# First cross-attention of a two-layer Perceiver: another order in its prologue, and rough maxima by halves

## Chip, cores and metric

One core of one Trainium2 chip. The metric is device time in microseconds (us) of one execution, and where several runs are shown, their median. Engines are named PE or TensorE (matrix products), DVE or VectorE, ACT or ScalarE, POOL or GpSimd, SP or SyncE (here it only issues transfers). "PEld" is TensorE's weight load.

## The reference, cut to what matters

Two layers, each with cross-attention, self-attention and an expert layer, are added one after the other to x of 16 batches x 64 rows x 128. The change lies in the first of these six blocks, and there before its loop. That block is

```
x  = x + L0_xattn(layernorm(x), ctx_768)         # x: 16 x 64 x 128, ctx: 16 x 1601 x 96

q   = (layernorm(x) @ Wq) in 8 heads of 64
k,v = (ctx @ Wk), (ctx @ Wv) in 8 heads of 64
out = softmax(q k^T * 64 ** -0.5) v,  joined over heads
return out @ Wo + bo
```

## The kernel before

The block is `l0_stage`. Query and key weights are folded for each head (`fold_queries`: Wq and Wk of a head become one matrix `mq0` of 128 x 96), so that scores are u times ctx transposed, with u = layernorm(x) times `mq0`, scaled. Value and output weights are folded likewise (`fold_values`, into `nv0`). A batch has 64 rows times 8 heads = 512 columns of u (the tile `U`) against 1601 context rows, which run in 13 tiles of 128.

Scores are computed exactly enough from rounded parts: ctx transposed is split into a rounded high part (`split_T_high`, a cast on VectorE) and the rest (`split_T_low`, a subtraction on GpSimd, in two halves), u likewise (`split_u_high`, `split_u_low`), ctx too (`nat_high` on ScalarE, `split_nat_low` on GpSimd). Before the scores of a batch, rough scores from the high parts alone give a maximum for each of the 512 columns: four row tiles of 128, each four products into PSUM banks 0 to 3 (`rough`), and one maximum over 1602 columns by VectorE (`take_max`). `turn_max` turns the four columns of maxima into a row, `write_max` puts it, negated, into the last row of u's high part, and the scores then come out less their maximum.

The prologue works out what the first batch needs. Each engine has its own program, in a fixed order, and engines meet at semaphores:

- SyncE loads x, the identity, query and key weights, the first ctxT, the first ctx, value and output weights with the bias bo, the second ctx; then it loads the next ctxT when `split_T_low` is through with the one before.
- VectorE makes layernorm statistics, eight tiles of Y = normalised x, then `split_T_high` of the first batch, `split_u_high`, four `take_max` with X = X + bo between the third and the fourth, `write_max`, and both casts of the second batch.
- TensorE folds the queries, turns all eight Y tiles (`turn_rows`, into banks 6 and 7), makes u of the first 128 rows (`first_u`, 8 products of 2 records each), then in turn `rough` of a row tile and two of the eight `second_u` (the u of rows 128 to 511, one head each, into banks 4 and 5), then `fold_values`, `turn_max` and the first scores.
- ScalarE copies `mq0`, both halves of the turned rows (`m.xT`), scales and copies u (`scale_u`), casts the first ctx, scales the eight `second_u` products, copies `nv0`.
- GpSimd sets constants (`m.ones` is the third), computes the layernorm's root, `split_T_low` in two halves, `split_u_low`, and two of `split_nat_low`.

After the prologue `by_pair` runs over the 16 batches: scores three tiles ahead, two exponentials of each tile on ScalarE, the low parts of the probabilities by turns on VectorE and GpSimd, and three products of a tile with ctx; rough products and maxima of the next batch are laid in between. In it the order on VectorE begins with the low part of tile 0.

Of the kernel before, what the change touches and what calls it, by code (L numbers as in the profile page):

```python
# [12 lines left out]
ALU = mybir.AluOpType  # L13
# [3 lines left out]
P = 128  # L17
# [4 lines left out]
D = 128  # L22
# [160 lines left out]
def l0_stage(nc, m, dram, lead, project, angles):  # L183
# [47 lines left out]
    with ExitStack() as ctx:  # L231
# [10 lines left out]
        mx, ident_r = sb("mx", [P, 2, 4], F32R), sb("ident_r", [P, P], F32R)  # L242
        recip = sb("recip", [P, H])

# [19 lines left out]
        with nc.Block() as block:  # L264
            @block.sync
            def _(sp):
# [38 lines left out]

                rows_turned.wait(sp, 2)
                for dst, src in m.loads[m.n_first_loads:]:
# [23 lines left out]

            def turn_rows(pe):
                for t in range(PAIRS):
                    rows_normed.wait(pe, t + 1)
                    ins = nc.tensor.transpose(ps[:, OB + t // 4, (t % 4) * P:(t % 4 + 1) * P], m.Y[:, t, :], m.ident[:])
                    if t % 4 == 3:
                        ins.then_inc(rows_turned.sem, 1)
# [11 lines left out]
            def second_u(pe, h):  # L349

                pe.wait_ge(u_copied, h + 1 if h >= 2 else h + 1)
                if h == 2:
                    xT_ready.wait(pe, 2)
                bank = SB + h % 2
                nc.tensor.matmul(ps[0:DC, bank, 0:3 * P], m.mq0[:, h, 0:DC], m.xT[:, P:BANK], start=True, stop=True
                                 ).then_inc(u_made, 1)
# [7 lines left out]
            def rough(pe, b, j, r):  # L364

                if r == 0:
                    pe.wait_ge(ctxT_high, 2 * j + 2)
                    pe.wait_ge(u_high, j + 1)
                if not (isinstance(j, int) and j == 0 and r == 0):
                    pe.wait_ge(rough_used, 4 * j + r)  # L370
                if r == 0 and not (isinstance(j, int) and j == 0):
                    pe.wait_ge(maxrow_written, j)
                for c in range(4):

                    lo = c * BANK if c < 3 else 3 * BANK - 1
                    n = min(BANK, CTX - lo)
                    ins = nc.tensor.matmul(ps[:, MAXB + c, 0:n], Uh[0:DC, b, r * P:(r + 1) * P],  # L377
                                           cTh[0:DC, b, lo:lo + n], start=True, stop=True)
                ins.then_inc(rough_ready, 1)

            def turn_max(pe, b, j):

                pe.wait_ge(rough_used, 4 * j + 4)
                for r in range(4):
                    ins = nc.tensor.matmul(ps[0:1, MAXB, r * P:(r + 1) * P], mx[:, b, r:r + 1], ident_r[:],
                                           start=True, stop=True)
                ins.then_inc(maxrow_turned, 1)
# [68 lines left out]
            def _(pe):  # L456
                pe.sem_inc(probs_used, REUSE)
                pe.wait_ge(x_loaded, 32)
                fold_queries(pe)
                turn_rows(pe)  # L460
                first_u(pe)
                for r in range(4):
                    rough(pe, 0, 0, r)
                    second_u(pe, 2 * r)
                    second_u(pe, 2 * r + 1)
                fold_values(pe)
# [73 lines left out]
            def _(act):  # L540
                act.wait_ge(mq_made, 1)
                nc.scalar.copy(m.mq0[:, :, 0:DC], ps[:, 0:2, :].rearrange("p b (h d) -> p (b h) d", d=P)[:, :, 0:DC]
                               ).then_inc(mq_copied, 1)
                for h in range(2):
                    rows_turned.wait(act, h + 1)
                    nc.scalar.copy(m.xT[:, h * BANK:(h + 1) * BANK], ps[:, OB + h, :]).then_inc(xT_ready.sem, 1)
                for n in range(2):
                    scale_u(act, n)
                act.wait_ge(nat_loaded[0], 32)
                nc.scalar.copy(nh[:, 0, :, 0:DC], m.ctx_nat[:, 0, :, 0:DC]).then_inc(nat_high, 2)  # L550
# [85 lines left out]
            def take_max(dve, b, j, r):  # L636
                dve.wait_ge(rough_ready, 4 * j + r + 1)
                nc.vector.tensor_reduce(mx[:, b, r:r + 1],  # L638
# [63 lines left out]
            def _(dve):  # L702
# [13 lines left out]
                for t in range(PAIRS):  # L716
                    V.tensor_scalar(m.Y[:, t, :], m.X[:, t, :], mv[:, t, 0:1], rstd[:, t:t + 1], ALU.subtract, ALU.mult
                                    ).then_inc(rows_normed.sem, 1)
                split_T_high(dve, 0, 0)
                dve.wait_ge(u_copied, 2)  # L720
                split_u_high(dve, 0, 0)
                for r in range(4):
                    take_max(dve, 0, 0, r)
                    if r == 2:

                        dve.wait_ge(vo_loaded, 48)
                        V.tensor_tensor(m.X[:], m.X[:], m.bo0[:].unsqueeze(1).broadcast_to([P, PAIRS, D]), ALU.add
                                        ).then_inc(x_steps, 1)
                write_max(dve, 0, 0)
                split_u_high(dve, 1, 1)  # L730
                split_T_high(dve, 1, 1)
                by_pair(dve, dve_batch)
                for g in range(len(GROUPS)):
# [4 lines left out]
                norm_steps.close(chain.n)  # L738
    for tally, n in ((var_ready, 1), (rstd_ready, 1), (rows_normed, PAIRS), (rows_turned, 2), (xT_ready, 2)):
        tally.close(n)  # L740
# [2079 lines left out]
```

## Time and profile before

| what | value |
|---|---|
| median of 3 runs | 1158.5 us (1156.67 to 1159.36) |
| own time of the profiled execution | 1159.41 us |
| span of its instructions | 1157.6 us |
| TensorE busy | 1076.2 us, 93% of the span, 7099 products |
| VectorE busy | 786.3 us, 68% |
| GpSimd busy | 600.1 us, 52% |
| ScalarE busy | 567.7 us, 49% |
| mean granted clock of TensorE | 0.975 |

The profile is one execution. Its own time is 1.8 us longer than the span, which runs from the first to the last instruction. Times in the timeline are counted from the span's start. A line of the timeline gives start and duration in us, the engine, the line of the program, the operation, the tile written and the tiles read (with "l_" ahead of tiles of this block, "ps" for PSUM), their shapes, and how many instructions are merged into the line; in brackets stands how long the engine had been idle and what ended it. Matrix products of float32 operands show two records each, transposes one. The granted clock is a share of TensorE's full clock of 2.4 GHz: 0.5 is 1.2 GHz. A line by stretch gives, behind the stretch and its length, the busy time and the instructions of PE, PEld, DVE, ACT and POOL, then that clock, the DMA engines' busy share and GB/s. A line by group gives the total of busy us and the mean ns of one, then the idle time before them.

### The profile page before, as it was taken

The numbers are of one execution on the slowest core, as the hardware profiler recorded it, in microseconds if no ns is written. First come the engines' busy times: TensorE is split into PE (matmuls) and PEld (weight loads), VectorE is DVE, ScalarE is ACT, GpSimd is POOL, SyncE is SP. The second block draws the span as 40 slices with busy tenths as digits, with TensorE's granted clock in tenths as the row PEclk, the third lists the DMA queues.
The fourth block names the chain that finished last, engine by engine and source line by source line (L and its number), as shares of the span: only waits on it lengthen the run. The fifth ranks groups of instructions, "written<-read, shape, count | busy, mean of one in ns | idle before, by whom it ended". The sixth has DMA issues, their size and how long they took to land. (4 is left out here: it accounts for less than half of the span.)

```text
span 1157.6 us, 20662 instructions
## 1 busy us (share of the span) xinstructions
PE 1076.2 (93%) x7099; PEld 849.5 (73%) x7120; DVE 786.3 (68%) x1910; ACT 567.7 (49%) x988; POOL 600.1 (52%) x507
## 2 busy tenths in 40 slices
PE   6999999999999989799977999789999978999998
PEld 4667777777777757556655899668898965769897
DVE  5466787777867878499945799768888865841112
ACT  2577767777677635344442333354343413543431
POOL 5466776677767556257760144476565533521110
PEclk9999999999999999999987999899999979999999
DMA  6244231113112000222101233343354301001110
GB/s 139 43 124 107 59 68 42 42 42 85 42 42 44 1 0 1 52 53 66 44 2 43 61 85 85 86 114 87 90 128 99 96 1 57 1 1 38 38 36 18
DMA packets 115857, 65.56 MB, mean 57 GB/s; under 512 B 91356, under 2 KB 110920, under 8 KB 115784
## 3 DMA queue, kind: packets, MB, share of 16 engines
q1 hardware_dynamic: 115784, 64.62, 23.5%
q8 instruction: 42, 0.69, 0.3%
q14 instruction: 31, 0.25, 0.1%
HBM read 63.86 MB, written 0.52 MB: 56 GB/s over the span
## 5 line engine op out<-in xcount | busy, mean ns | idle before, releaser
L565 POOL TENSOR_TENSOR l_probs_low<-l_probs,l_probs_high 128x512 fp32r<-128x512 f32 x96 | 128.4, 1338 | 128.0 <-ACT l_probs L520 128.0
L519 ACT ACTIVATE l_probs_high<-ps 128x512 fp32r<-128x512 f32 (+1 forms) x208 | 124.8, 600 | 83.9 <-PE ps L400 82.6
L2571 DVE SCALAR_TENSOR_TENSOR X<-ps,gates,X 128x128 f32<-128x128 f32 x328 | 88.5, 342 | 112.7 <-PE ps L2442 112.5
L638 DVE TENSOR_REDUCE l_mx<-ps 128x1 fp32r<-128x1602 f32 x64 | 116.8, 1825 | 64.2 <-PE ps L377 64.2
L2499 ACT ACTIVATE e_hid<-ps,e_b 128x1024 f32<-128x1024 f32 x68 | 75.9, 1117 | 117.5 <-PE ps L2432 117.5
L2442 PEld LDWEIGHTS ps<-e_w,e_hid 128*128 128x128 f32 x1088 | 127.1, 194 | 7.5 <-issue 3.8
L2442 PE MATMUL ps<-e_w,e_hid 128*128 128x128 f32 x1088 | 128.8, 278 | 3.4 <-DVEq L2565 3.4
L666 DVE TENSOR_TENSOR l_probs_low<-l_probs,l_probs_high 128x512 fp32r<-128x512 f32 (+1 forms) x112 | 119.0, 1067 | 16.1 <-ACT l_probs L520 15.8
L520 ACT ACTIVATE l_probs<-ps 128x512 f32<-128x512 f32 (+1 forms) x208 | 123.9, 595 | 0.0
L1882 POOL TENSOR_TENSOR l_krec<-l_n,nhalf 128x26 f32<-128x26 f32 x16 | 71.6, 4477 | 65.5 <-DVE l_n L2198 65.4
L398 PE MATMUL ps<-l_u_high,l_ctxT_high 97*128 97x512 f32 (+1 forms) x208 | 89.1, 428 | 1.8 <-ACT l_probs L520 0.8
L2362 POOL CAST e_w_high<-e_w 128x128 fp32r<-128x128 f32 (+1 forms) x41 | 14.8, 362 | 146.2 <-issue 84.3
L446 PE MATMUL ps<-l_probs_low,l_ctx_high 128*97 128x512 f32 (+1 forms) x208 | 83.7, 402 | 3.3 <-DVE l_probs_low L666 2.1
L440 PE MATMUL ps<-l_probs_high,l_ctx_high 128*97 128x512 f32 (+1 forms) x208 | 85.4, 411 | 0.0
L400 PE MATMUL ps<-l_u_low,l_ctxT_high 97*128 97x512 f32 (+1 forms) x208 | 82.1, 395 | 0.0
L399 PE MATMUL ps<-l_u_high,l_ctxT_low 97*128 97x512 f32 (+1 forms) x208 | 82.0, 394 | 0.0
L441 PE MATMUL ps<-l_probs_high,l_ctx_low 128*97 128x512 f32 (+1 forms) x208 | 81.9, 394 | 0.0
L565 POOL TENSOR_TENSOR l_ctxT_low<-l_ctxT,l_ctxT_high 96x896 fp32r<-96x896 f32 (+1 forms) x32 | 62.8, 1965 | 3.2 <-DVE l_ctxT_high L634 3.2
L377 PE MATMUL ps<-l_ctxT_high,l_u_high 96*128 96x512 f32 (+1 forms) x256 | 58.1, 348 | 3.0 <-DVE l_mx L638 1.7
L377 PEld LDWEIGHTS ps<-l_ctxT_high,l_u_high 96*128 96x128 f32 x256 | 48.0, 189 | 16.6 <-DVE l_mx L638 3.6
L2430 PE MATMUL ps<-e_x_high,e_w_high 128*128 128x512 f32 x136 | 58.7, 431 | 0.9 <-issue 0.9
L1946 PE MATMUL ps<-l_probs,l_ctx 128*97 128x128 f32 x416 | 57.1, 295 | 2.4 <-DVE X L2248 1.4
(376 smaller groups left out, 2439.3 us busy)
## 6 DMA issues: line engine op xcount, KB each, us to landing
l_ctxT<-in_ctxT SPq DMA_DIRECT2D x32, 600.4 KB, 4.8
ctx_nat<-in_ctx SPq DMA_DIRECT2D x16, 576.0 KB
l_ctx<-in_ctx SPq DMA_DIRECT2D x16, 576.0 KB
wide_context<-in_ctx SPq DMA_DIRECT2D x9, 576.0 KB
e_w<-in_w SPq DMA_DIRECT2D x18, 256.0 KB, 3.1
e_w<-in_w SPq DMA_DIRECT2D x64, 64.0 KB, 2.0
e_context<-in_ctx SPq DMA_DIRECT2D x7, 576.0 KB
X<-in_x SPq DMA_DIRECT2D x1, 512.0 KB, 3.7
```

Of the source, the lines that this page charges most:

```text
L377: ins = nc.tensor.matmul(ps[:, MAXB + c, 0:n], Uh[0:DC, b, r * P:(r + 1) * P], cTh[0:DC, b, lo:lo + n], start=True, stop=True)
L398: nc.tensor.matmul(out, cTh[:, b, cols], Uh[:, b, :], start=True, stop=False)
L400: nc.tensor.matmul(out, cTh[:, b, cols], Ul[:, b, :], start=False, stop=True).then_inc(scores_ready, 1)
L440: nc.tensor.matmul(out, nh[0:r, b, k, :], ph[0:r, s, :], start=k == 0, stop=False)
L446: nc.tensor.matmul(out, nh[0:r, b, k, :], pl[0:r, s, :], start=False, stop=k == KT - 1).then_inc(probs_used, 1)
L519: nc.scalar.activation(ph[0:r, s, :], score, ACT.Exp).then_inc(probs_high, 1)
L520: nc.scalar.activation(probs[0:r, s, :], score, ACT.Exp).then_inc(exps_ready, 1)
L565: return nc.gpsimd.tensor_tensor(out, x, high, ALU.subtract)
L638: nc.vector.tensor_reduce(mx[:, b, r:r + 1], ps[:, MAXB:MAXB + 4, :].rearrange("p c n -> p (c n)")[:, 0:CTX + 1], axis=AX.X, op=ALU.max).t ...
L666: nc.vector.tensor_tensor(pl[0:r, s, :], probs[0:r, s, :], ph[0:r, s, :], ALU.subtract).then_inc(low_even, 1)
L2442: ins = nc.tensor.matmul(ps[:, 4 + 2 * (i % 2) + tile // 4, (tile % 4) * P:(tile % 4 + 1) * P], hid[:, i % 2, c, tile * P:(tile + 1) * P], ...
L2571: V.scalar_tensor_tensor(out=m.X[:, tile, :], in0=ps[:, bank + tile // 4, (tile % 4) * P:(tile % 4 + 1) * P], scalar=m.gates[:, tile, e:e ...
```

## The change

- TensorE begins with eight products of `m.ones` (1 row by 128 against 1 row by 256 columns) into bank 4, as soon as `m.ones` is set; nothing reads them.
- VectorE casts ctxT of the first batch (`split_T_high`) behind the first Y tile, ahead of the other seven. Before, it came behind all eight.
- TensorE turns the first Y tile alone, makes `first_u`, and then turns the other seven. ScalarE copies the first turned tile by itself, scales both blocks of u, and then copies tiles 1 to 3 and 4 to 7. SyncE's wait for turned rows counts three marks instead of two.
- The rough products of the first batch run in eight halves (`first_rough`): even ones fill banks 0 and 1 (1024 columns), odd ones 2 and 3 (578). A half waits only for the maximum taken two halves earlier. VectorE takes eight maxima into `half_mx` and one `max` of the two halves. One `second_u` stands behind each half from the second on. Semaphore counts of the later batches move by 5 or 4.
- X = X + bo moves behind `write_max` and both casts of the second batch.

```diff
-            def turn_rows(pe):
-                for t in range(PAIRS):
+            def turn_rows(pe, tiles):
+                for t in tiles:
                     rows_normed.wait(pe, t + 1)
                     ...
-                    if t % 4 == 3:
+                    if t in (0, 3, 7):
                         ins.then_inc(rows_turned.sem, 1)
...
             def second_u(pe, h):
+                if h == 0:
+                    xT_ready.wait(pe, 2)
                 if h == 2:
-                    xT_ready.wait(pe, 2)
+                    xT_ready.wait(pe, 3)
...
+            def first_rough(pe, i):
+                r, half = divmod(i, 2)
+                if i == 0:
+                    pe.wait_ge(ctxT_high, 2)
+                    pe.wait_ge(u_high, 1)
+                if i >= 2:
+                    pe.wait_ge(rough_used, i - 1)
+                for c in range(2 * half, 2 * half + 2):
+                    lo = c * BANK if c < 3 else 3 * BANK - 1
+                    n = min(BANK, CTX - lo)
+                    ins = nc.tensor.matmul(ps[:, MAXB + c, 0:n], Uh[0:DC, 0, r * P:(r + 1) * P],
+                                           cTh[0:DC, 0, lo:lo + n], start=True, stop=True)
+                ins.then_inc(rough_ready, 1)
...
             def _(pe):
                 pe.sem_inc(probs_used, REUSE)
+                pe.wait_ge(buffers_set, 3)
+                for _ in range(8):
+                    nc.tensor.matmul(ps[:, SB, 0:256], m.ones[0:1, 0:P], m.ones[0:1, 0:256], start=True, stop=True)
                 pe.wait_ge(x_loaded, 32)
                 fold_queries(pe)
-                turn_rows(pe)
+                turn_rows(pe, range(0, 1))
                 first_u(pe)
-                for r in range(4):
-                    rough(pe, 0, 0, r)
-                    second_u(pe, 2 * r)
-                    second_u(pe, 2 * r + 1)
+                turn_rows(pe, range(1, PAIRS))
+                for i in range(8):
+                    first_rough(pe, i)
+                    if i >= 1:
+                        second_u(pe, i - 1)
+                second_u(pe, 7)
                 fold_values(pe)
                 turn_max(pe, 0, 0)
...
-                for h in range(2):
-                    rows_turned.wait(act, h + 1)
-                    nc.scalar.copy(m.xT[:, h * BANK:(h + 1) * BANK], ps[:, OB + h, :]).then_inc(xT_ready.sem, 1)
+                def copy_rows(part, lo, hi):
+                    rows_turned.wait(act, part + 1)
+                    nc.scalar.copy(m.xT[:, lo * P:hi * P], ps[:, OB + lo // 4, lo % 4 * P:lo % 4 * P + (hi - lo) * P]
+                                   ).then_inc(xT_ready.sem, 1)
+                copy_rows(0, 0, 1)
                 for n in range(2):
                     scale_u(act, n)
+                copy_rows(1, 1, 4)
+                copy_rows(2, 4, 8)
...
                 for t in range(PAIRS):
                     V.tensor_scalar(m.Y[:, t, :], m.X[:, t, :], mv[:, t, 0:1], rstd[:, t:t + 1], ALU.subtract, ALU.mult
                                     ).then_inc(rows_normed.sem, 1)
-                split_T_high(dve, 0, 0)
+                    if t == 0:
+                        split_T_high(dve, 0, 0)
                 dve.wait_ge(u_copied, 2)
                 split_u_high(dve, 0, 0)
-                for r in range(4):
-                    take_max(dve, 0, 0, r)
-                    if r == 2:
-                        dve.wait_ge(vo_loaded, 48)
-                        V.tensor_tensor(m.X[:], m.X[:], m.bo0[:].unsqueeze(1).broadcast_to([P, PAIRS, D]), ALU.add
-                                        ).then_inc(x_steps, 1)
+                for i in range(8):
+                    dve.wait_ge(rough_ready, i + 1)
+                    r, half = divmod(i, 2)
+                    V.tensor_reduce(half_mx[:, r, half:half + 1],
+                                    ps[:, MAXB + 2 * half:MAXB + 2 * half + 2, :].rearrange("p c n -> p (c n)")[
+                                        :, 0:(2 * BANK, CTX + 1 - 2 * BANK)[half]],
+                                    axis=AX.X, op=ALU.max).then_inc(rough_used, 1)
+                dve.wait_ge(rough_used, 8)
+                V.tensor_tensor(mx[:, 0, :], half_mx[:, :, 0], half_mx[:, :, 1], ALU.max).then_inc(rough_used, 1)
                 write_max(dve, 0, 0)
                 split_u_high(dve, 1, 1)
                 split_T_high(dve, 1, 1)
+                dve.wait_ge(vo_loaded, 48)
+                V.tensor_tensor(m.X[:], m.X[:], m.bo0[:].unsqueeze(1).broadcast_to([P, PAIRS, D]), ALU.add
+                                ).then_inc(x_steps, 1)
                 by_pair(dve, dve_batch)
```

## Rows read from the trace of the kernel before

**Rows 1.** Stretches: us, busy PE PEld DVE ACT POOL, granted clock, DMA.
```profile
13.60:17.40 3.80, 3.78 (x17) 3.38 (x16) 0.00 (x0) 1.18 (x2) 3.35 (x2) 1.00 0.95 193
18.60:30.20 11.60, 9.35 (x32) 4.97 (x32) 8.40 (x5) 4.43 (x9) 4.22 (x3) 1.00 0.15 45
...
36.00:40.00 4.00, 3.98 (x18) 2.81 (x17) 1.94 (x2) 2.56 (x6) 3.43 (x3) 1.00 0.02 4
```

**Rows 2.** Timeline up to the first rough product: start, us, what; idle before.
```profile
8.17 3.70 PE L320 MATMUL ps<-wkT,wqT 64*128 64x96 f32 x16 [8.17 <-DMA wkT<-in_wkT]
10.06 2.14 DVE L717 TENSOR_SCALAR Y<-X,l_mv,l_rstd 128x128 f32<-128x128 f32 x8 [1.60 <-POOL l_rstd L618]
...
11.91 0.80 ACT L542 COPY mq<-ps 128x768 f32<-128x768 f32 x1 [9.87 <-PE ps L320]
12.12 0.98 DVE L634 CAST l_ctxT_high<-l_ctxT 96x1601 fp32r<-96x1601 f32 x1
...
13.24 3.71 POOL L565 TENSOR_TENSOR l_ctxT_low<-l_ctxT,l_ctxT_high 96x896 fp32r<-96x896 f32 x2 [3.22 <-DVE l_ctxT_high L634]
...
13.68 3.70 PE L344 MATMUL ps<-xT,mq 128*96 128x128 f32 x16
...
18.04 0.42 DVE L630 CAST l_u_high<-U 96x512 fp32r<-96x512 f32 x1 [4.94 <-ACT U L502]
...
18.61 0.98 PE L377 MATMUL ps<-l_ctxT_high,l_u_high 96*128 96x512 f32 x4 [1.23 <-DVE l_u_high L630]
```

**Rows 3.** Timeline from the first rough maximum to the first score product.
```profile
19.62 1.82 DVE L638 TENSOR_REDUCE l_mx<-ps 128x1 fp32r<-128x1602 f32 x1 [1.16 <-PE ps L377]
...
21.50 1.00 PE L377 MATMUL ps<-l_ctxT_high,l_u_high 96*128 96x512 f32 x4 [0.57 <-DVE l_mx L638]
...
22.33 1.51 PE L355 MATMUL ps<-xT,mq 128*96 128x384 f32 x4
...
30.35 1.96 PE L328 MATMUL ps<-wo,wvT 64*96 64x128 f32 x16 [0.67 <-ACT U L502]
...
33.45 0.47 PE L398 MATMUL ps<-l_u_high,l_ctxT_high 97*128 97x512 f32 x1 [0.82 <-issue]
```

**Rows 4.** Timeline of the memset of ones, and of two products of 256 columns.
```profile
0.86 0.52 POOL L603 MEMSET ones<- 1x512 f32 x1
...
742.93 1.01 PE L1997 MATMUL ps<-wkv,ln_x_b 96*1 96x256 f32 x2
```

**Rows 5.** Groups by line: a maximum and a copy out of PSUM.
```profile
L891 DVE TENSOR_REDUCE a_mx<-ps 128x8 f32<-128x512 f32 x32 | 22.0, 686 | 5.7 <-PE ps L962 5.3
...
L1083 ACT COPY a_oT<-ps 128x128 f32<-128x128 f32 x16 | 4.3, 268 | 28.1 <-PE ps L976 28.1
```

**Rows 6.** The first ctxT load: its issue, and us from issue to landing.
```profile
3.34 0.62 SPq L268 DMA_DIRECT2D l_ctxT<-in_ctxT  x1
...
l_ctxT<-in_ctxT SPq DMA_DIRECT2D x1, 600.4 KB, 7.1
```

**Rows 7.** Timeline late in the stage, GpSimd and VectorE side by side.
```profile
403.23 1.29 POOL L565 TENSOR_TENSOR l_probs_low<-l_probs,l_probs_high 128x512 fp32r<-128x512 f32 x1
403.29 1.31 DVE L784 TENSOR_SCALAR Y<-X,lead_mv,lead_rstd 128x128 f32<-128x128 f32 x1
```

**Rows 8.** Timeline: bias sum, first low part, the product that reads it.
```profile
27.20 1.21 DVE L727 TENSOR_TENSOR X<-X,bo 128x1024 f32<-128x1024 f32 x1
...
35.54 0.69 DVE L666 TENSOR_TENSOR l_probs_low<-l_probs,l_probs_high 128x512 fp32r<-128x512 f32 x1 [0.84 <-ACT l_probs L520]
...
38.62 0.40 PE L446 MATMUL ps<-l_probs_low,l_ctx_high 128*97 128x512 f32 x1
```

**Rows 9.** Timeline: TensorE behind two pauses; the first one's stretch.
```profile
478.01 0.33 PE L1004 MATMUL ps<-ident,Y 128*128 128x128 f32 x1 [2.60 <-POOL Y L1189]
...
478.00:481.80 3.80, 3.79 (x18) 2.91 (x19) 0.00 (x0) 0.70 (x3) 1.05 (x4) 0.56 0.00 0
...
633.06 3.75 PE L2442 MATMUL ps<-e_w,e_hid 128*128 128x128 f32 x16 [3.43 <-DVEq L2565]
```

More of the change, by code:

```diff
@@ L242, in l0_stage @@
         mx, ident_r = sb("mx", [P, 2, 4], F32R), sb("ident_r", [P, P], F32R)
-        recip = sb("recip", [P, H])
+        recip, half_mx = sb("recip", [P, H]), sb("half_mx", [P, 4, 2])
         on = m.mq0[0:DC + 1]
@@ L304, in _ @@
                     reload_nat(b, 2 + b)
-                rows_turned.wait(sp, 2)
+                rows_turned.wait(sp, 3)
                 for dst, src in m.loads[m.n_first_loads:]:
@@ L368, in rough @@
                     pe.wait_ge(u_high, j + 1)
-                if not (isinstance(j, int) and j == 0 and r == 0):
-                    pe.wait_ge(rough_used, 4 * j + r)
-                if r == 0 and not (isinstance(j, int) and j == 0):
+                pe.wait_ge(rough_used, 4 * j + r + 5)
+                if r == 0:
                     pe.wait_ge(maxrow_written, j)
@@ L379, in rough @@
                 ins.then_inc(rough_ready, 1)
+            def first_rough(pe, i):
[11 more added lines that the diff above has]
+                ins.then_inc(rough_ready, 1)
             def turn_max(pe, b, j):
-                pe.wait_ge(rough_used, 4 * j + 4)
+                pe.wait_ge(rough_used, 4 * j + 9)
                 for r in range(4):
@@ L636, in take_max @@
             def take_max(dve, b, j, r):
-                dve.wait_ge(rough_ready, 4 * j + r + 1)
+                dve.wait_ge(rough_ready, 4 * j + r + 5)
                 nc.vector.tensor_reduce(mx[:, b, r:r + 1],
@@ L738, in _ @@
                 norm_steps.close(chain.n)
-    for tally, n in ((var_ready, 1), (rstd_ready, 1), (rows_normed, PAIRS), (rows_turned, 2), (xT_ready, 2)):
+    for tally, n in ((var_ready, 1), (rstd_ready, 1), (rows_normed, PAIRS), (rows_turned, 3), (xT_ready, 3)):
         tally.close(n)
```

## The prediction

> **What bounds the kernel now.** I first read a table of busy time by stretch. From 36 us on TensorE works 3.98 of 4 us [rows 1]: the loop over batches is bound by the matrix engine and has fixed work, so whatever brings the loop forward is gained whole, and nothing else in the change is. In the prologue it is not so: between 18.60 and 30.20 us TensorE works 9.35 of 11.60 us and VectorE 8.40 [rows 1]; they take turns. Next comes the timeline, to see the chain. `fold_queries` starts when wkT lands (8.17) and takes 3.70; ScalarE copies mq (11.91 to 12.71) and then four turned tiles; `first_u` runs 13.68 to 17.38; the cast `split_u_high` stands at 18.04 and the first rough products at 18.61 [rows 2]. From there the chain is products, maximum over all 1602 columns (1.82), products again, once every 2.9 us (18.61, 21.50), four times; `fold_values` at 30.35, the turned maxima, and the first score product at 33.45 [rows 3]. That 33.45 is the number to move.
>
> One thing is read from durations: two blocks of 16 float32 records, `first_u` and `fold_values`, take 3.70 and 1.96 us [rows 2, 3], a ratio of 1.9. The granted-clock column says 1.00 for `first_u` [rows 1], but that is half pace, 1.2 instead of 2.4 GHz; the first products at full pace are the rough ones at 18.61.
>
> **The change part by part.** *Unused products.* Eight products of 1 row by 256 columns, 16 records, can start when `ones` is set, at 1.38 [rows 4]. Two records of 256 columns took 1.01 at half pace [rows 4], less a drain of about 0.2, so about 0.41 each: 16 last 6.5 and end near 7.9, before wkT at 8.17. With the drain in each they would end at 9.5. Delay of the fold: 0 to 1.3; I take 0, the sum without a doubled drain. Whether products of a single row raise the clock no row shows. Bounds: nothing, or full pace from 8.17. I take full pace: they stream columns without a pause, as `first_u` did (3.70 us of it) before the pace rose.
>
> *First tile ahead.* At full pace the fold's 16 records last 1.96: 8.17 to 10.13. mq copied 10.17 to 10.97 (0.80 [rows 2]); one turned tile copied, 0.27 by the 128x128 copy [rows 5], to 11.24, where the old order copied four. The first Y, at 10.06 plus 0.27, and its transpose are done by then. `first_u` 11.35 to 13.3; `split_u_high` comes 0.66 behind it (17.38 to 18.04): 13.97 to 14.39; rough products 0.15 later at 14.54, against 18.61. That is 4.1 us, were nothing else in the way.
>
> *The cast moved ahead of seven Y tiles.* This is the step that I think gives most of it back. `split_T_high` now stands behind the first Y; ctxT was issued at 3.34 and landed 7.1 later [rows 6], so it runs 10.44 to 11.42. Its end releases GpSimd, which starts `split_T_low` 0.14 later (13.10 to 13.24) and computes 3.71 us in two halves [rows 2]. In the old order VectorE had nothing to do meanwhile. Now seven Y tiles and `split_u_high` are queued there. What that does is seen late in the stage: a Y tile of the same form that started 0.06 us behind a GpSimd subtraction of 1.29 took 1.31, to just behind its end [rows 7], where eight Y tiles take 2.14 [rows 2], 0.27 each. So a Y waits for a running subtraction. I let one Y pass ahead of the first half and one between the halves; the first half (896 of 1601 columns) ends near 13.6, the second at 15.4, and five Y tiles end at 16.8 (5 x 0.27). `split_u_high` runs 16.7 to 17.1, the rough products start at **17.26**. The bounds are 14.54 (no wait) and 17.5 (no Y between the halves); I take the row. The Trainium skill, "SBUF — State Buffer", section "Who interferes with whom", says that VectorE and GpSimd share a port pair which the first to start holds for its whole instruction, with `tensor_scalar` and casts among those that can claim it. The trace agrees (1.31 against 0.27); by a rule of no contention the sum would start at 14.54.
>
> Behind the waiting Y on VectorE stands only `split_u_high`; TensorE waits for it behind seven transposes, ScalarE with the two copies of turned rows and the cast of ctx. The last copies end near 17.8 and the cast of ctx (1.3, at the mq copy's 0.80 for 768 columns) near 19.1, while the third second-u product, which waits for what ScalarE does next, is due near 20.5 (17.26 + 1.5 x 2.14): covered by 0.9 after its own scaling. SP's wait for three marks instead of two, and its next ctxT load behind `split_T_low` (15.4 instead of 16.95), come earlier than before; its data are wanted at 30. No cost.
>
> *Maxima by halves.* A maximum over 512 columns takes 0.69 [rows 5], one over 1602 takes 1.82 [rows 3]: 1.04 ns a column, so 1.22 for 1024 and 0.76 for the rest, 1.98 for a row tile instead of 1.82. In two bank pairs the products of one half run beside the maximum of the other. TensorE's own work for a row tile is 0.83 (21.50 to 22.33) for the rough products and 1.31 (1.51 less a drain of 0.2) for two second-u products [rows 3]: 2.14, more than VectorE's 1.98. So the pitch goes from 2.9 to 2.14, 8.56 for four. Before, the last second-u pair ended at 22.33 + 2 x 2.92 + 1.51 = 29.68, `fold_values` came 0.67 later and the scores 3.10 after it. Now: 8.56 + 0.2 + 0.67 + 3.10 = 12.5 from the first rough product to the scores, against 14.84. Combining the halves (128x4, at most a Y's 0.27) lies beside `fold_values`.
>
> *Bias sum behind.* 1.21 us [rows 8] go behind the second cast of ctxT: 33.45 + 0.42 + 0.98 + 1.21 = 36.06 on the old scale, so the first low part (35.54) is 0.5 late. Its reader is at 38.62 [rows 8], 2.4 after it ended; covered. Without that cover it would cost 0.5.
>
> *The clock in the new gap.* From 13.3 to 17.26 TensorE has seven transposes only. It fell to half behind shorter pauses: 2.60 idle, then a stretch granted 0.56; 3.43 idle, then 16 records in 3.75 [rows 9]. So I expect the clock to fall here. By those rows the dense work behind it runs at half for 3.4 us or more, of which half is lost: 1.7 to 2.5; I take 2.0. Bounds: 0, and 8.56 if the whole stage ran so. If the seven transposes are enough to hold the clock up, the 2.0 are saved.
>
> **Sum.** 17.26 + 12.5 = 29.8 at full pace, 31.8 with the loss: 1.7 us ahead of 33.45. The profiled execution's own time is 1159.41 (span 1157.6): 1157.7; the median of the runs, 1158.5, lies 0.9 below it, so 1156.8. One more choice: before's profile had full pace just as its rough products began, and an execution in which it rises later pays in the same stage, 0 to 2. I take 0.7 for the runs at large: **1156.1**.
>
> **Rivals.**
> *The Y tiles get through* (the lock does not bite, or they slip by between). Rough at 14.54, no gap, scores at 27.0: 6.4 ahead, and with the same 0.9 and 0.7 it is 1151.4. For: nothing but the short time a Y needs. Against: [rows 7]. Chance 0.16.
> *The unused products do not raise the clock.* Fold to 11.9, mq copied at 12.8, one tile at 13.1, `first_u` 13.2 to 16.9, seven transposes at half pace (0.23 each) to 18.5, rough at 18.6; the lock is then hidden. Scores at 31.1, or 33 if half pace reaches into the rough stage: 1156 to 1158, about 1157. For: no row shows it raised by one-row products; `fold_queries` (3.70) did not raise it. Chance 0.22.
> *Half pace through the rough stage* (slower). The gap drops the clock and the alternation of products and waits does not bring it back. With each of the four row tiles at 4.28 the scores come at 17.26 + 12.5 + 8.56 = 38.3, 4.9 late: 1159.41 + 4.9 - 0.9, about 1163. The point from which it decides is 3.7 us lost, or 7.4 us at half pace. For: the fall itself [rows 9]. Against: before's own rough stage, with pauses, kept full pace [rows 3]. Chance 0.10.
> *My forecast*: 0.52.
>
> **How the numbers follow.** 0.2% of this kernel is 2.3 us, about what a measurement can tell from no change. My forecast's 2.4 sits on that line: its loss of 1.7 to 2.5, its 0 to 2 for before's clock and one tile more or less at the lock put 0.30 above and 0.22 within. The open lock gives 0.16 faster. The unused-product rival gives 0.08 faster, 0.14 same. The long half pace gives 0.07 slower, 0.03 same. Faster 0.54, same 0.39, slower 0.07. The range runs from the open lock to the edge where half pace eats the gain: 1151.2 to 1159.2.
>
> **What would show it.** Right: the fold's 16 records near 2 us; Y tiles of over 1 us under `split_T_low`; rough products near 17.3 with TensorE idle before them; maxima of 1.22 and 0.76 at a pitch of 2.1, or twice that while at half pace; the bias sum between the casts and the first low part with no wait of TensorE behind it. Wrong: all Y tiles at 0.27 to 13.3, a fold of 3.7, or scores later than 33.4.

## The result, and the profile after

| | before | changed |
|---|---|---|
| median of 20 runs each, same chip, us | 1159.92 (1156.67 to 1161.90) | 1154.55 (1152.74 to 1159.66) |
| ratio, 95% interval | | 0.9966 [0.9955, 0.9978] |
| profiled execution, us (span) | 1159.41 (1157.6) | 1153.84 (1152.0) |
| first rough product / first score product, us | 18.61 / 33.45 | 18.49 / 31.83 |
| from first score product to the end, us | 1124.1 | 1120.2 |

The change gains 0.34%, some 3.9 us (0.0034 x 1159.9; the means of the runs are 1159.7 and 1155.8). The medians lie 5.4 us apart, because the changed kernel's runs fall in two groups, twelve from 1152.7 to 1155.8 us and eight from 1157.4 to 1159.7. Only 1.6 us of the gain (33.45 to 31.83) is to be seen where it was made. The timeline of the changed kernel up to the first rough product (start, us, engine, line, operation, tiles, in brackets the idle time before and what ended it) answers to [rows 2]:

```profile
1.43 7.19 PE L475 MATMUL ps<-ones 1*128 1x256 f32 x16 [1.43 <-POOL ones L627]
...
8.71 3.70 PE L320 MATMUL ps<-wkT,wqT 64*128 64x96 f32 x16
9.59 0.35 DVE L741 TENSOR_SCALAR Y<-X,l_mv,l_rstd 128x128 f32<-128x128 f32 x1 [1.60 <-POOL l_rstd L642]
...
11.17 0.99 DVE L658 CAST l_ctxT_high<-l_ctxT 96x1601 fp32r<-96x1601 f32 x1 [1.23 <-DMA l_ctxT<-in_ctxT]
...
12.08 5.04 DVE L741 TENSOR_SCALAR Y<-X,l_mv,l_rstd 128x128 f32<-128x128 f32 x7
12.30 3.71 POOL L589 TENSOR_TENSOR l_ctxT_low<-l_ctxT,l_ctxT_high 96x896 fp32r<-96x896 f32 x2 [2.75 <-DVE l_ctxT_high L658]
...
13.55 3.70 PE L344 MATMUL ps<-xT,mq 128*96 128x128 f32 x16 [0.75 <-ACT xT L566]
...
17.92 0.42 DVE L654 CAST l_u_high<-U 96x512 fp32r<-96x512 f32 x1 [0.81 <-ACT U L522]
...
18.49 1.36 PE L392 MATMUL ps<-l_ctxT_high,l_u_high 96*128 96x512 f32 x4
```

Taken singly, two of the seven Y tiles, and the second half of GpSimd's subtraction:

```profile
12.33 2.13 DVE L741 TENSOR_SCALAR Y<-X,l_mv,l_rstd 128x128 f32<-128x128 f32 x1
...
14.34 1.68 POOL L589 TENSOR_TENSOR l_ctxT_low<-l_ctxT,l_ctxT_high 96x705 fp32r<-96x705 f32 x1
...
14.38 1.71 DVE L741 TENSOR_SCALAR Y<-X,l_mv,l_rstd 128x128 f32<-128x128 f32 x1
```

Three things stand here. The unused products keep TensorE busy for 7.19 us, and the fold behind them still takes 3.70: they did not raise the clock. The seven Y tiles take 5.04 us beside GpSimd's subtraction, where eight took 2.14 [rows 2]: one tile is held until the first half ends (12.33 to 14.46), one until the second does (14.38 to 16.09), and the others queue behind them. And that costs nothing, because TensorE, at half pace, is in `first_u` until 17.25; VectorE stands idle for 0.81 us before the cast. So the rough products begin at 18.49, only 0.12 us earlier than before.

The timeline of the changed kernel from there to the first scores, answering to [rows 3, 8]:

```profile
19.62 1.89 DVE L750 TENSOR_REDUCE l_half_mx<-ps 128x1 f32<-128x1024 f32 x2 [1.27 <-PE ps L392]
...
20.89 0.73 PE L392 MATMUL ps<-l_ctxT_high,l_u_high 96*128 96x512 f32 x2 [0.35 <-DVE l_half_mx L750]
...
22.94 0.77 PE L392 MATMUL ps<-l_ctxT_high,l_u_high 96*128 96x512 f32 x2
...
28.73 1.96 PE L328 MATMUL ps<-wo,wvT 64*96 64x128 f32 x16 [0.67 <-ACT U L522]
...
31.83 0.47 PE L413 MATMUL ps<-l_u_high,l_ctxT_high 97*128 97x512 f32 x1 [0.82 <-issue]
...
33.01 1.21 DVE L760 TENSOR_TENSOR X<-X,bo 128x1024 f32<-128x1024 f32 x1
...
34.14 0.68 DVE L690 TENSOR_TENSOR l_probs_low<-l_probs,l_probs_high 128x512 fp32r<-128x512 f32 x1
...
36.99 0.39 PE L461 MATMUL ps<-l_probs_low,l_ctx_high 128*97 128x512 f32 x1
```

The busy time of the changed kernel in the stretch of [rows 1], PE first:

```profile
18.60:30.20 11.60, 10.58 (x47) 6.76 (x47) 7.73 (x9) 5.62 (x10) 4.19 (x3) 1.00 0.10 26
```

Here is the gain: a row tile every 2.05 us (20.89, 22.94) instead of 2.9, TensorE busy for 10.58 us of the stretch instead of 9.35, and the scores at 31.83.

### The profile page after: what moved, and what is told of

Its sections match the earlier page's. It is cut to its first block and busy times, and to the rows that moved or that the text cites. A ratio compares the mean times of both kernels' runs of the same rounds, so it can differ in the third digit from the quotient of the medians.

```text
span 1152.0 us, 20701 instructions
## 1 busy us (share of the span) xinstructions
PE 1081.3 (94%) x7115; PEld 852.5 (74%) x7136; DVE 789.9 (69%) x1915; ACT 568.5 (49%) x989; POOL 599.9 (52%) x507
## 5 line engine op out<-in xcount | busy, mean ns | idle before, releaser
L662 DVE TENSOR_REDUCE l_mx<-ps 128x1 fp32r<-128x1602 f32 x60 | 109.5, 1825 | 60.6 <-PE ps L378 60.6
L413 PEld LDWEIGHTS ps<-l_u_high,l_ctxT_high 97*128 97x128 f32 (+1 forms) x208 | 38.3, 184 | 22.7 <-ACT l_probs L540 10.5
L1976 PEld LDWEIGHTS ps<-l_probs,l_ctx 128*97 128x97 f32 x416 | 52.3, 178 | 3.0 <-issue 3.0
```

Of the source, the lines that this page charges most:

```text
L413: nc.tensor.matmul(out, cTh[:, b, cols], Uh[:, b, :], start=True, stop=False)
L662: nc.vector.tensor_reduce(mx[:, b, r:r + 1], ps[:, MAXB:MAXB + 4, :].rearrange("p c n -> p (c n)")[:, 0:CTX + 1], axis=AX.X, op=ALU.max).t ...
L1976: ins = nc.tensor.matmul(ps[0:DC + 1, OB, 0:P], nat[:, j % BUFS, k, :], probs[:, j % 2, k, :], start=k == 0, stop=k == FULL)
```

## The experiments

Three questions were open: whether the unused products, the order or the halves bring the gain (e1, e2, e4, e5, e9); whether a microsecond of the prologue is a microsecond of the time (e6); and where the rest of the 3.9 us comes from (e10 to e13). e7 and e8 try for more.

Twelve runs; "score" is the start of the first score product in the profile, "clock" the granted clock averaged over the runs. Each ratio is against runs of the kernel before on the same chip (median 1159.0 beside e1 to e5, 1158.1 beside e6 to e9, 1159.6 beside e10; their clock 0.972, 0.972 and 0.971).

| kernel | median, us | ratio, interval | clock | rough | score |
|---|---|---|---|---|---|
| changed | 1154.6 | 0.9966 [0.9955, 0.9978] | 0.975 | 18.49 | 31.83 |
| e1 no unused products | 1153.8 | 0.9967 [0.9952, 0.9982] | 0.975 | 18.97 | 32.33 |
| e2 unused products of 128 rows | 1154.7 | 0.9972 [0.9958, 0.9986] | 0.971 | 16.86 | 32.31 |
| e4 e2, cast behind all Y tiles | 1154.6 | 0.9966 [0.9950, 0.9982] | 0.971 | 16.94 | 29.89 |
| e5 halves and bias sum alone | 1154.5 | 0.9969 [0.9955, 0.9982] | 0.974 | 17.79 | 30.75 |
| e6 scores delayed | 1156.8 | 0.9980 [0.9968, 0.9993] | 0.975 | 18.37 | 32.54 |
| e7 e4, GpSimd waits | 1152.8 | 0.9946 [0.9927, 0.9964] | 0.974 | 15.41 | 28.35 |
| e8 e7, pause filled | 1151.5 | 0.9935 [0.9916, 0.9953] | 0.975 | 14.60 | 27.55 |
| e9 e5, bias sum between | 1154.9 | 0.9971 [0.9955, 0.9987] | 0.974 | 18.19 | 32.75 |
| e10 e8 with whole maxima | 1156.6 | 0.9963 [0.9945, 0.9982] | 0.972 | 14.99 | 29.83 |

**e1: the changed kernel without the unused products.**

```diff
-                pe.wait_ge(buffers_set, 3)
-                for _ in range(8):
-                    nc.tensor.matmul(ps[:, SB, 0:256], m.ones[0:1, 0:P], m.ones[0:1, 0:256], start=True, stop=True)
```

> The changed kernel without its eight unused products. Theory (products of a single row do not raise TensorE's clock; the gain comes from the maxima by halves): the fold of the queries still takes 3.7 us and begins up to 0.5 us sooner, as nothing stands ahead of it; rough products at 18.0 to 18.5, first scores at 31.3 to 31.8; the time is that of the changed kernel or up to 0.5 us less, 4 to 4.5 us below before. Rival (the unused products help, in the fold or by an earlier rise of the clock behind it): scores at 32.5 or later, and 1 us or more slower than the changed kernel.

0.9967 against 0.9966: the one-row products are worth nothing that the runs can show. The fold takes 3.70 with and without them. The rough products start at 18.97 and the scores at 32.33, later than expected (18.0 to 18.5, 31.3 to 31.8), because the fold waited for wkT until 9.20. Where the fold waits for this load, it starts between 7.79 (e9) and 9.20, so the two columns of starts carry more than a microsecond of the load's scatter; the time from rough products to scores doesn't.

**e2: the same products over 128 rows**, so that the array's rows are all fed (the operand is a slot of `probs`, set to ones by VectorE; nobody reads the products).

```diff
+        full, full_set = probs[:, 4, 0:256], m.sem("l0_full_set")
...
-                    nc.tensor.matmul(ps[:, SB, 0:256], m.ones[0:1, 0:P], m.ones[0:1, 0:256], start=True, stop=True)
+                    nc.tensor.matmul(ps[:, SB, 0:256], full[:, 0:P], full, start=True, stop=True)
```

> The changed kernel with the eight unused products over 128 rows instead of one (a tile that is set to ones; nothing reads the products). Theory (the row count is what kept the clock down): the fold takes about 2.0 us and first_u about 2.0, first_u ends near 13.3 to 13.8; then the wait of VectorE's seven Y tiles for GpSimd's subtractions stands bare: first rough products at 17.0 to 17.8 behind an idle TensorE, scores at 29.6 to 31.8, 0 to 2 us below the changed kernel. Rival (products that nobody reads do not raise the clock, or the fold is not limited by it): fold 3.7, scores at 31.8 as in the changed kernel.

The timeline of e2:

```profile
1.21 6.24 PE L476 MATMUL ps<-l_probs 128*128 128x256 f32 x16 [1.21 <-DVE l_probs L729]
...
8.38 1.99 PE L321 MATMUL ps<-wkT,wqT 64*128 64x96 f32 x16 [0.93 <-DMA wkT<-in_wkT]
...
11.34 5.04 DVE L743 TENSOR_SCALAR Y<-X,l_mv,l_rstd 128x128 f32<-128x128 f32 x7
11.52 1.96 PE L345 MATMUL ps<-xT,mq 128*96 128x128 f32 x16 [0.89 <-ACT xT L567]
11.57 3.71 POOL L590 TENSOR_TENSOR l_ctxT_low<-l_ctxT,l_ctxT_high 96x896 fp32r<-96x896 f32 x2 [1.95 <-DVE l_ctxT_high L659]
...
15.41 1.40 PE L336 MATMUL ps<-ident,Y 128*128 128x128 f32 x5 [1.30 <-DVE Y L743]
...
16.86 1.67 PE L393 MATMUL ps<-l_ctxT_high,l_u_high 96*128 96x512 f32 x4
...
32.31 0.47 PE L414 MATMUL ps<-l_u_high,l_ctxT_high 97*128 97x512 f32 x1 [0.82 <-issue]
```

Busy time of PE, PEld, DVE, ACT and POOL, granted clock, DMA share and GB/s in two stretches of e2:

```profile
13.50:16.80 3.30, 1.80 (x7) 0.83 (x6) 3.22 (x7) 1.07 (x2) 1.77 (x2) 0.97 1.24 240
16.80:23.40 6.60, 6.55 (x16) 4.21 (x15) 3.88 (x4) 2.69 (x4) 4.25 (x3) 0.50 0.30 83
```

This is the forecast's path: the fold at full pace (1.99), then the Y tiles hold TensorE up (it waits 1.30 us for one), and behind that gap, in which TensorE works 1.80 of 3.30 us, it runs at 0.50 for 6.60 us. That the gap is what brings the clock down is read from the order of events alone. What the full pace brought, the fall takes back: rough products 1.6 us earlier than in the changed kernel, scores 0.5 later, beyond the expected 29.6 to 31.8, and the ratio is no better (0.9972 against 0.9966).

**e4: e2, and the cast of ctxT back behind all eight Y tiles.**

```diff
-                    if t == 0:
-                        split_T_high(dve, 0, 0)
+                split_T_high(dve, 0, 0)
```

> As the kernel with unused products over 128 rows, and in addition the cast of ctxT goes back behind all eight Y tiles. Theory (GpSimd's subtractions, released by that cast, hold up the Y tiles): the Y tiles take 2.1 us and end near 11.7 to 12, only the cast of u can still wait for one subtraction; rough products at 14.5 to 15.8, scores at 27 to 28.5, 3 to 5 us below the changed kernel, 7 to 9 below before. Rival (the Y tiles were slow for another reason, or TensorE's own chain sets the start): rough products no earlier than with the cast ahead, no gain over that kernel.

The timeline of e4, VectorE and GpSimd:

```profile
9.60 2.14 DVE L743 TENSOR_SCALAR Y<-X,l_mv,l_rstd 128x128 f32<-128x128 f32 x8 [1.60 <-POOL l_rstd L643]
...
12.79 3.72 POOL L590 TENSOR_TENSOR l_ctxT_low<-l_ctxT,l_ctxT_high 96x896 fp32r<-96x896 f32 x2 [3.22 <-DVE l_ctxT_high L659]
...
15.27 1.52 DVE L655 CAST l_u_high<-U 96x512 fp32r<-96x512 f32 x1 [2.63 <-ACT U L523]
```

The Y tiles are at 0.27 again; now the cast of u meets the subtraction and takes 1.52 instead of 0.42. The lock moved to the next VectorE operation. `first_u` was at half pace for most of its time (3.50 us). Scores at 27 to 28.5 and 3 to 5 us less time were expected. The scores came at 29.89, 1.9 us ahead of the changed kernel's, and the ratio did not move.

**e5: the kernel before with the halves and the bias sum alone**; no unused products, the old order of tiles and cast.

> The kernel before with only the rough maxima by halves (with one second-u product behind each half) and the bias sum moved behind the casts; the order of rows, of the casts and no unused products as before. Theory (the gain in the prologue comes from the halves alone): rough products at 18.6, pitch 2.1 instead of 2.9, scores at 31.0 to 32.0, within 0.5 us of the changed kernel, about 3.5 to 4.5 below before if the changed kernel's whole gain comes from here, 1.5 to 2.5 if the rest came from elsewhere. Rival (the order of the rows carries the gain): scores at 33 or later, less than 1 us below before.

0.9969 [0.9955, 0.9982], as the whole change: the halves, with the bias sum behind, are enough for its gain. The new order without them was not run; in three profiles of the changed kernel its rough products start at 18.49, 18.58 and 18.23, against 18.61 and 18.87 in two of before. The timeline of e5:

```profile
17.79 0.97 PE L390 MATMUL ps<-l_ctxT_high,l_u_high 96*128 96x512 f32 x4 [1.23 <-DVE l_u_high L644]
...
27.64 1.96 PE L328 MATMUL ps<-wo,wvT 64*96 64x128 f32 x16 [0.67 <-ACT U L516]
...
30.75 0.47 PE L411 MATMUL ps<-l_u_high,l_ctxT_high 97*128 97x512 f32 x1 [0.82 <-issue]
```

From the first rough product to the scores 12.96 us at full pace, against 14.84 before. The early 17.79 is not the halves' doing: `first_u` took 2.52 us here, the clock rising within it, instead of 3.70.

**e6: the changed kernel with its first scores put off** by three unused products.

```diff
                 turn_max(pe, 0, 0)
+                for _ in range(3):
+                    nc.tensor.matmul(ps[0:DC, SB, :], m.mq0[:, 0, 0:DC], m.xT[:, 0:BANK], start=True, stop=True)
```

> The changed kernel with three more products that nobody reads (96 by 512 columns, float32) between the turned maxima and the first scores: they put about 2.6 us of TensorE's time there, of which 0.8 fall into a wait that is there anyway, so the first score comes about 1.7 us later and all else is as in the changed kernel. Theory (the prologue's shift is added to a time that is otherwise the same): mean time 1.5 to 2 us above the changed kernel's 1155.8, mean granted clock as there (0.975). Rival (how often the clock falls in the later stages hangs on when the loop starts, and that is where over 2 us of the gain came from): the mean granted clock moves by 0.002 or more and the time by another amount, as far as before's 1158.8 or back below the changed kernel.

From `fold_values` to the scores it is 4.32 us instead of 3.10: the delay was 1.2, less than intended. By the ratios it cost 1.6 us (0.0014 x 1159), with intervals that overlap. That the loop takes over what the prologue gains agrees with this; part of the gain stays with the scores nearly where they were before.

**e7 and e8: e4, with GpSimd's low part held back until u is cast (e7), and two more 128-row products in TensorE's pause ahead of `first_u` (e8).**

```diff
                 rstd_ready.wait(pool, 1)
+                pool.wait_ge(u_high, 1)
                 for half in range(2):
                     split_T_low(pool, 0, 0, half)
...
                 turn_rows(pe, range(0, 1))
+                for _ in range(2):
+                    nc.tensor.matmul(ps[:, SB, 0:256], full[:, 0:P], full, start=True, stop=True)
                 first_u(pe)
```

> As the kernel with full-row unused products and the cast of ctxT behind all Y tiles, and in addition GpSimd's subtractions for ctxT wait until the cast of u is through, so that nothing of VectorE waits for them. Theory (the cast of u waited 1.1 us for them): that cast takes 0.42 again; first rough products at 15.6 to 15.9 if the clock still falls in the gap ahead of first_u, at 14.2 to 14.6 if not; scores at 27 to 28.8 against 29.9, and 1 to 2.5 us less in the mean at the same granted clock. Rival (the subtractions are wanted sooner than the scores): scores no earlier, a wait of the score products for the low parts.

> As the kernel in which the subtractions wait, with two more full-row unused products between the first turned tile and first_u, where TensorE waits for ScalarE's copies. Theory (the pause and the half-row fold let the clock fall there): the clock stays up until the rough stage, first_u takes 2.0, rough products at 14.0 to 14.6, scores at 26.9 to 27.6: about 5 us ahead of the changed kernel in the prologue, 3 to 5 less in time. Rival (the gain ahead of the loop is lost again later): scores that early, but a time within 1 us of the changed kernel's.

The timeline of e8:

```profile
8.27 1.99 PE L321 MATMUL ps<-wkT,wqT 64*128 64x96 f32 x16 [0.52 <-DMA wkT<-in_wkT]
...
11.43 1.95 PE L345 MATMUL ps<-xT,mq 128*96 128x128 f32 x16
...
14.03 0.42 DVE L658 CAST l_u_high<-U 96x512 fp32r<-96x512 f32 x1 [1.01 <-ACT U L525]
...
14.59 3.75 POOL L592 TENSOR_TENSOR l_ctxT_low<-l_ctxT,l_ctxT_high 96x896 fp32r<-96x896 f32 x2 [4.63 <-DVE l_u_high L658]
14.60 0.97 PE L393 MATMUL ps<-l_ctxT_high,l_u_high 96*128 96x512 f32 x4 [0.47 <-DVE l_u_high L658]
...
27.55 0.76 PE L414 MATMUL ps<-l_u_high,l_ctxT_high 97*128 97x512 f32 x1 [0.82 <-issue]
28.11 0.63 PE L415 MATMUL ps<-l_u_high,l_ctxT_low 97*128 97x512 f32 x1
```

With the clock up and no lock, the rough products start at 14.60, where the forecast's sum without the lock had them (14.54), and the scores at 27.55. By its ratio e8 is the fastest version run, 0.9935 [0.9916, 0.9953], ahead of both kernels; e7's interval overlaps it, and each has six runs. Some of it is given back at once: the products of 0.40 us take 0.63 here, at half pace.

**e9: e5 with the bias sum left in the rough stage**, behind the sixth half.

> The kernel before with the maxima by halves alone, and the bias sum left between the maxima (behind the sixth half) instead of behind the casts. Theory (TensorE sets the pitch by halves, with about 0.2 us to spare a row tile on VectorE): the 1.21 us of the sum delay the last maxima by about 1, the scores by 0 to 0.6, because fold_values stands between; time within 0.6 us of halves alone with the sum moved. Rival (the sum sits on the path): scores 1.2 later than with the sum moved.

0.9971 against 0.9969: where the bias sum stands can't be told from the time. The trace tells more. From rough products to scores it is 14.56 us, 1.6 more than in e5, but not by the sum, which runs at 26.47: from the rough products of the sixth half to `fold_values` it is 4.83 us (24.81 to 29.64) against 4.82 in e5. The 1.6 are lost ahead of it, where the clock fell after it had been up for the first rough products (0.97 at 18.19):

```profile
20.21 1.22 PE L390 MATMUL ps<-l_ctxT_high,l_u_high 96*128 96x512 f32 x2 [0.35 <-DVE l_half_mx L739]
...
20.20:23.60 3.40, 3.39 (x7) 2.17 (x8) 2.21 (x3) 0.67 (x2) 2.23 (x2) 0.50 0.03 9
```

**e10: e8 with whole maxima**, the bias sum again behind the third.

> The head of e8 (full rows on TensorE, GpSimd's low part behind the scaled u) with whole maxima and the bias sum behind the third maximum, as in the kernel before. Rough products should start near 14.6 as in e8; with 14.84 us from there to the scores, as before, these start near 29.4 instead of 27.55, 4.0 earlier than before's 33.45. Theory A, that the halves raise the mean granted clock because TensorE stands for less time in the rough stage: the clock stays near before's 0.9717, and the time is 1158.4 - 4.0, near 1154.4. Theory B, that the higher mean clock comes with the place of the later stages in time and not from the halves: the clock is near 0.9745, and the time is some 2 us lower, near 1152.4. A rival to both, that whole maxima lose nothing because something behind the first scores waits anyway: 1151.5, as e8.

The timeline of e10:

```profile
14.99 0.97 PE L380 MATMUL ps<-l_ctxT_high,l_u_high 96*128 96x512 f32 x4 [0.47 <-DVE l_u_high L644]
...
17.88 1.00 PE L380 MATMUL ps<-l_ctxT_high,l_u_high 96*128 96x512 f32 x4 [0.58 <-DVE l_mx L652]
...
29.83 0.63 PE L401 MATMUL ps<-l_u_high,l_ctxT_high 97*128 97x512 f32 x1 [0.82 <-issue]
```

14.84 us from rough to scores, as before. By the ratios whole maxima cost 3.2 us against e8 (0.0028 x 1159); between the profiles' stretches it is 1.9. The gain over before, 4.3 us, and a clock of 0.972 lie nearer to theory A (4.0, 0.9717) than to B (6.0, 0.9745). But e4, which has the halves, has the same clock (0.971) and ratio (0.9966 against 0.9963) with its scores at nearly the same place (29.89 against 29.83): the halves by themselves do not bring the higher clock, as A has it.

**e11, e12, e13: the kernels before and after once more, for further profiles.**

> The kernel before, unchanged, for a second profile. Theory A (half pace in the rough stage): its records of the granted clock show TensorE at 1.2 GHz for a stretch between 18.6 and 33.4, where the first profile shows none, and the first score comes later than 33.45 by a microsecond or more. Theory B: the stretch up to the first score is again at full pace, first score within 0.5 us of 33.45, and the half pace that the changed kernel does not have lies behind 900 us, in the low part products, where the first profile has 17.0 us of it against 6.8.

> The changed kernel, unchanged, for a second profile. If the half pace behind 900 us hangs on the program, the stretch 900 to 1060 shows a granted clock of 0.98 again (before: 0.95 in both profiles); if it is chance from execution to execution, 0.95 can appear, and the execution is then 2 to 3 us longer than 1153.8. Up to the first score everything as in the first profile: fold 3.70, seven Y tiles near 5.04, rough products within 0.5 of 18.5, scores within 0.5 of 31.8.

> The same for a third profile: as for the second; three profiles with 0.98 in the stretch from 900 to 1060 would speak for the program, one with 0.95 for chance.

They took 1159.7, 1157.4 and 1158.0 us; a run of before beside e12 and e13 took 1156.5. The stretch behind 900 us, with the granted clock third from the end, in the first profile of before (e11 has the same 0.95):

```profile
900.00:1060.00 160.00, 146.50 (x924) 118.25 (x931) 95.22 (x254) 65.55 (x121) 60.32 (x69) 0.95 0.10 27
```

In the first profile of the changed kernel, with two VectorE operations of later stages on either side of it:

```profile
884.07 2.06 DVE L2240 TENSOR_TENSOR l_s<-ps,l_krec 128x1024 f32<-128x1024 f32 x2 [0.56 <-PE ps L1957]
...
1085.95 2.16 DVE L2601 SCALAR_TENSOR_TENSOR X<-ps,gates,X 128x128 f32<-128x128 f32 x8 [16.43 <-PE ps L2472]
...
900.00:1060.00 160.00, 146.09 (x957) 118.55 (x963) 93.44 (x252) 64.91 (x119) 59.97 (x68) 0.98 0.10 26
```

In e12, the same three lines:

```profile
884.06 2.07 DVE L2240 TENSOR_TENSOR l_s<-ps,l_krec 128x1024 f32<-128x1024 f32 x2 [0.56 <-PE ps L1957]
...
1089.51 2.16 DVE L2601 SCALAR_TENSOR_TENSOR X<-ps,gates,X 128x128 f32<-128x128 f32 x8 [16.43 <-PE ps L2472]
...
900.00:1060.00 160.00, 146.44 (x925) 118.36 (x931) 93.42 (x252) 64.71 (x119) 59.91 (x68) 0.95 0.10 26
```

In e13, with some early microseconds of the loop ahead of it:

```profile
33.80:40.60 6.80, 6.80 (x18) 4.75 (x18) 3.56 (x3) 2.59 (x5) 5.63 (x4) 0.50 0.00 0
900.00:1060.00 160.00, 146.07 (x952) 118.31 (x958) 96.80 (x257) 66.45 (x123) 62.24 (x70) 0.98 0.11 29
```

The prologue repeats: scores at 33.71 in e11, at 31.80 in e12 and 31.18 in e13, with the seven Y tiles at 5.04 and 5.03. What lies behind it doesn't. From the first score to the end it is 1124.1 and 1124.2 us in before, 1120.2, 1123.8 and 1125.1 in the changed kernel. One and the same program has 0.98 or 0.95 behind 900 us: the changed kernel's first profile and e12 have their scores 0.03 us apart and stand alike at 884.07 and 884.06, and at the later operation e12 is 3.56 us behind. The first profile of before has these two operations at 886.09 and 1091.47, 205.38 apart as e12's 205.45, where the changed kernel's first profile has 201.88. So of the 5.5 us that the first two profiles differ by there, 2.0 arise ahead of 884 us, and 3.5 in a stretch that takes the longer value in one execution of the changed kernel too; they can't be put down to the change. e13 loses elsewhere: it has 0.98 behind 900 us, and half pace from 33.8 to 40.6.

All three profiles with whole maxima (before, e10, e11) have 0.95 behind 900 us, and two of the eleven with halves (e4, e12). Whether the change makes it rarer, or fourteen profiles are too few, is not shown. Theory A's place for the loss, the rough stage, finds no support in before: e11's rough products take 0.97 to 1.00 us for four, full pace, as in the first profile.

## Why the prediction came out as it did

The time lies in its range, 1.5 us under the forecast, and the direction held. The way there was another: the kernel took the path of the rival in which the unused products do not raise the clock (rough products at 18.49 where the rival had 18.6, scores at 31.83 where it had 31.1 to 33). That the scores stand where the forecast put them is luck.

- *The loop takes over what the prologue gains*: in the main, as far as e6 and e8 can show (1.2 us later, about 1.6 slower; 5.9 earlier in the profile, 7.5 faster). But e4 has its scores 1.9 us ahead of the changed kernel's at the same ratio, and what lies behind the first score took 1120.2 to 1125.1 us in three executions of one program: a gain of two microseconds is carried on, and can be hidden by this scatter.
- *Unused products, "full pace from 8.17"*: **failed.** One-row products left TensorE at 1.2 GHz; the fold took 3.70, not 1.96, and stood behind them until 8.71 (the delay of 0.54 lies inside its bounds). e2 shows what was missing: 6.24 us of the same products over 128 rows raise it, 7.19 over one do not. The reason given, that they stream columns without a pause, was not enough; the rival had a chance of 0.22.
- *First tile ahead*: its worth was overrated with it. From the fold's start to the rough products it is 9.78 us, 10.44 before: 0.66, of which the fold's delay takes 0.54.
- *The lock*: shown, in the changed kernel (5.04 for seven tiles), in e2 (rough products at 16.86, forecast 17.26) and in e4 (1.52). The forecast's order of waits gives 5.4 us (11.42 to 16.8) where the seven tiles took 5.04; the one that began 0.03 behind a subtraction of 2.07 took 2.13. The Trainium skill, "SBUF — State Buffer", section "Who interferes with whom", says that the engine that comes second is blocked for the other's whole instruction; the trace agrees. But in the changed kernel the lock ends 0.8 us before the cast that waits for the slower `first_u` (17.12 to 17.92), so it cost nothing.
- *The clock in the gap*, 2.0 us: not in the changed kernel, whose clock had not yet risen. In e2 it is there: 15.45 us from rough to scores instead of 12.95, 2.5 lost, the upper end of the 1.7 to 2.5. e9 lost 1.6 to a fall in the same stage without that gap ahead of it.
- *Halves*: held. The pitch was 2.05 to 2.09 (forecast 2.14), and 12.95 us from rough to scores at full pace (e4, e5, e8) where 12.5 were forecast; nearly all of the missing 0.45 is the second-u products, which now run half a row tile behind: in e5 the last of them ends 9.18 us after the first rough product, where the forecast had 8.76.
- *Bias sum*: no cost. The reader of the first low part comes 2.2 us after the low part's end (34.82 to 36.99).
- *The sum*: scores at 31.8 forecast, 31.83 measured, by terms that cancel: the start 1.2 us late, the loss of 2.0 to the clock not there. Forecast 17.26 + 12.5 + 2.0; measured 18.49 + 12.95 + 0.39, the last being the first rough products, still partly at half pace (1.36 instead of 0.97).
- *The 0.7 for a late rise of before's clock*: not borne out as a term. Neither profile of before shows half pace in its rough stage. e9, which reaches that stage in before's order, does, at a cost of 1.6 us, so such executions exist; how often before has them is open. The runs gained 3.9 us where 2.4 were forecast; the scores explain 2.0 (mean of two profiles of before, 33.58, of three after, 31.60). Over the runs the changed kernel also has the higher granted clock, 0.975 against 0.972, and so have e1 and e5 to e9, but not e2, e4 and e10. Between the first profiles of the two kernels the further difference lies behind 884 us, in stages that the change doesn't touch and where e12 and e4 (halves) show the same 0.95 as before. Why the runs of most versions with halves have the higher mean clock stays open.

## What to carry to other kernels

Before products are spent on raising the clock, look at whether the block behind them gets shorter: here the one-row products did nothing, and the clock that 128-row ones raised showed in the time only once GpSimd's subtraction no longer stood in front of the cast of u (e2 0.9972 and e4 0.9966, e7 0.9946). An operation that releases GpSimd early can hold up what is queued on VectorE, as the seven Y tiles here: hold GpSimd back until the critical cast is through (e7), rather than move the cast about. And splitting a maximum into halves over two bank pairs pays although VectorE works longer (1.89 instead of 1.82), since the products of one half run beside the maximum of the other.

## What the runs showed of the hardware

- 7.19 us of products over one row leave TensorE at half pace (fold 3.70); 6.24 us over 128 rows raise it (fold 1.99).
- A Y tile that starts just behind a GpSimd subtraction lasts until just behind its end (2.13 us beside 2.07, 1.71 beside 1.68), and what is queued waits with it: seven tiles 5.04 us instead of about 1.9 (7 x 0.27). Maxima that read PSUM beside GpSimd's subtractions aren't held: 1.89 for a pair throughout.
- The same program's stretch from the first score to the end varied by 4.8 us between three executions (1120.2 to 1125.1); 3.5 of it can arise between 884 and 1090 us alone, where the stretch from 900 to 1060 is granted 0.98 or 0.95. Over fourteen profiles the time from the first score to the end rises by 0.23 us for each microsecond that the records show at half pace (from 1119.6 us with 52.7 at half pace in e7 to 1126.4 with 77.0 in e10; correlation 0.85). A pair of profiles that differ by 5 us says little of a change worth 2.
